# A decoder layer on one core: two groups of expert tiles in place of three, and where finished batches are stored from

### What does this kernel compute?

```python
# x: (16, 256, 128); ctx: (16, 64, 128); mask: (16, 256, 64)
x = x + self_attention(layernorm(x))            # 16 heads of 8
x = x + cross_attention(layernorm(x), ctx, mask)  # 16 heads of 64
h = layernorm(x)
logits = h @ w_router.T                          # 8 experts
top_v, top_i = top_k(logits, 2)
gates = softmax(top_v)
# mixed = sum over the two chosen experts e:
#   gate_e * (gelu(h @ w1[e].T + b1[e]) @ w2[e].T + b2[e])     w1[e]: (512, 128)
return x + mixed
```

### What does the change do?

The groups are of 10 and 6 batches, so 27 + 19 = 46 tiles: 21 beside attention in steps 11 to 15, and 25 late. No batch is combined within the steps; the ten of the first group are combined beside late tiles 30 to 42, the six of the second behind the last tile. Batches of the first group are stored by ScalarE's queue, two tiles after the combine's place; those of the second still by SyncE's. In the late stage SyncE loads six tiles ahead, where it was eight.

```diff
-GROUPS = (8, 5, 3)
+GROUPS = (10, 6)
-BESIDE = {9: 5, 10: 5, 11: 5, 12: 4, 13: 4, 14: 6, 15: 6}
+BESIDE = {11: 3, 12: 4, 13: 4, 14: 5, 15: 5}
 NL = 2 * NW
+AHEAD = NL - 2
-COMBINED = {14: (0, 1, 2), 15: (3, 4, 5), 16: (6, 7)}
-COMBINED_LATE = {43: 8, 45: 9, 47: 10, 49: 11, 51: 12}
+COMBINED = {}
+COMBINED_LATE = {30: 0, 31: 1, 32: 2, 33: 3, 34: 4, 35: 5, 36: 6, 38: 7, 40: 8, 42: 9}
# scalar_program
+        def store_out(b):
+            ac.wait_ge("combine", b + 1)
+            eng.dma_start(out[b].rearrange("(n p) d -> p n d", p=P), x3_all[:, b, :, :]).then_inc(sem["out"], 16)
             keep_y(t[5])
+            for b in COMBINED.get(j - 1, ()) if j < NB else ():
+                store_out(b)
         first = sum(BESIDE.values())
+        stored = [b for j in COMBINED if j + 1 >= NB for b in COMBINED[j]]
             if t > first:
                 keep_y(t - 1)
+            if t >= first + 2 and stored:
+                store_out(stored.pop(0))
+            if t - 2 in COMBINED_LATE:
+                store_out(COMBINED_LATE[t - 2])
         keep_y(len(TILES) - 1)
+        for t in range(len(TILES) - 2, len(TILES)):
+            if t in COMBINED_LATE:
+                store_out(COMBINED_LATE[t])
# sync_program
-            for b in COMBINED.get(j - 1, ()):
-                store_out(b)
         for t in range(sum(BESIDE.values()), len(TILES)):
-            tile_step(t, NL)
-            if t in COMBINED_LATE:
-                store_out(COMBINED_LATE[t])
+            tile_step(t, AHEAD)
         for b in range(FIRST[-1], NB):
             store_out(b)
```

### What does the profiler show before the change?

The page is one execution under the profiler, slowest core; times in us unless marked ns, Lnnn a source line. Parts: engine busy times, 40 slices in busy tenths (PEclk is TensorE's granted clock), DMA queues, the critical chain, the costliest instruction groups (busy, mean ns, idle before and its releaser), DMA issues.

```text
span 941.2 us, 17244 instructions
## 1 busy us (share of the span) xinstructions
PE 768.4 (82%) x5928; PEld 540.4 (57%) x5928; DVE 565.2 (60%) x1206; ACT 460.4 (49%) x850; POOL 434.1 (46%) x556
## 2 busy tenths in 40 slices
PE   4477879898898897887989898989898787478790
PEld 3453355656455454454567675757576676367680
DVE  7565775787878877867865656474754342333331
ACT  1135554463654644525466767575757253134350
POOL 1111443556665676664635343344444463724315
PEclk9687887898999977958899999999999977879895
DMA  3375563654657625515484656665235545547622
GB/s 137 78 205 146 154 163 116 173 137 150 154 164 178 149 76 128 112 56 121 144 240 154 170 181 158 193 146 178 78 125 174 180 140 158 155 146 218 197 75 56
DMA packets 138421, 137.90 MB, mean 147 GB/s; under 512 B 16542, under 2 KB 113838, under 8 KB 138334
## 3 DMA queue, kind: packets, MB, share of 16 engines
q1 hardware_dynamic: 118958, 121.06, 46.3%
q0 software_dynamic: 4096, 8.40, 2.9%
q10 hardware_dynamic: 15280, 7.34, 2.7%
HBM read 85.92 MB, written 50.44 MB: 145 GB/s over the span
## 4 chain that ended last, share of the span: by engine, by line
PE 62%; DVE 16%; ACT 6%; issue 6%; DMA 3%; SPq 3%; another core or an unknown queue 2%; ACTq 1%; POOL 1%; POOLq 0%; DVEq 0%
PE small L646 12%; PE small L577 7%; PE sums L496 6%; DVE max_a L1140 5%; PE small L563 5%; PE big L483 4%; PE big L345 4%; PE big L347 3%; PE big L346 3%; PE sums L345 2%; PE small L644 2%; PE sums L346 2%; PE sums L347 2%; PE big L459 2%
## 5 line engine op out<-in xcount | busy, mean ns | idle before, releaser
L1140 DVE TENSOR_REDUCE max_a<-big 128x4 f32<-128x1024 f32 x106 | 125.7, 1217 | 71.5 <-PE big L459 71.5
L845 ACT ACTIVATE probs<-big 128x1024 f32<-128x1024 f32 x114 | 110.7, 1028 | 39.8 <-PE big L483 37.2
L1579 POOL DMA_INDIRECT fold_gh<-y_dram,y_slots x64 | 66.6, 1040 | 103.5 <-DMA y_dram<-key_or_y 50.1
L646 PE MATMUL small<-setup_or_hidden 128*128 128x128 f32 x720 | 112.5, 303 | 0.0
L646 PEld LDWEIGHTS small<-setup_or_hidden 128*128 128x128 f32 x720 | 94.6, 205 | 6.5
L1521 POOL TENSOR_TENSOR a_lo<-buffer,a_hi 128x1024 fp32r<-128x1024 f32 x16 | 37.8, 2364 | 119.6 <-ACT a_hi L796 119.6
L496 PE MATMUL sums<-probs,v_cols 128*32 128x256 f32 x1024 | 84.6, 404 | 9.4 <-ACT probs L845 5.0
L1569 POOL DMA_INDIRECT xs_dram<-xn,slots x64 | 65.0, 1016 | 58.9 <-DVE slots L1301 41.5
L1536 POOL TENSOR_TENSOR buffer<-buffer,max_b 128x1024 f32<-128x1024 f32 x32 | 60.8, 1900 | 63.9 <-DVE max_b L1221 63.9
L563 PE MATMUL small<-ident,buffer 128*128 128x128 f32 x256 | 47.8, 341 | 23.7 <-DVE x2t_lo L1207 15.0
L577 PE MATMUL small<-buffer 128*128 128x128 f32 x512 | 65.2, 289 | 0.0
(11 more groups left out here) (289 smaller groups left out, 1871.5 us busy)
## 6 DMA issues: line engine op xcount, KB each, us to landing
fold_gh<-w_dram SPq DMA_DIRECT2D x35, 512.0 KB
setup_or_hidden<-w SPq DMA_DIRECT2D x45, 258.0 KB
buffer<-a_all SPq DMA_DIRECT2D x16, 512.0 KB, 4.6
buffer<-u_all SPq DMA_DIRECT2D x16, 512.0 KB
u_all<-buffer SPq DMA_DIRECT2D x30, 256.0 KB, 3.2
y_dram<-key_or_y ACTq DMA_DIRECT2D x53, 128.0 KB
parts_dram<-parts SPq DMA_DIRECT2D x32, 192.0 KB, 2.4
q_stack<-parts_dram SPq DMA_DIRECT2D x32, 192.0 KB, 4.6
```

The costliest lines, as they stand in the source:

```text
L646: last = eng.matmul(ps[:, m * D:(m + 1) * D], hidden[t % 2][:, f, m * P:(m + 1) * P], w2_of(t)[:, f * D:(f + 1) * D], start=False, stop=(f ...
L845: eng.activation(probs[u % NPROB][:, :, :].rearrange("p h s -> p (h s)"), big.at("key", b, u)[:, :], ACT.Exp, scale=SCALE_A).then_inc(sem[ ...
L1140: eng.tensor_reduce(max_a[:, m, h0:h0 + 4].rearrange("p (a half) -> p half a", half=2), big.at("max", b, u)[:, :].rearrange("p (half a t) ...
L1579: eng.indirect_dma_start(yb[b % 2][:, at, :], None, y_dram[GROUP_OF[b]], bass.IndirectOffsetOnAxis(ap=y_slots[:, b, at:at + 1], axis=0), b ...
```

### How long did it take before?

| what | value |
|---|---|
| median of 3 runs | 944.06 us (942.41 to 961.99) |
| the profiled execution: own time, span | 942.93 us, 941.2 us |
| busy: TensorE, VectorE, ScalarE, GpSimd | 768.4, 565.2, 460.4, 434.1 us |
| one gather of GpSimd (L1579), mean of 64 | 1040 ns |
| one scatter of GpSimd (L1569), mean of 64 | 1016 ns |
| moved by DMA | 137.90 MB, 147 GB/s |

### What was expected?

TensorE was taken to bound the kernel while attention and experts share it, and late. Savings of 24, 5, 12 and 8 us against costs of 29, 5 and 15 us summed to 0: 944 us, range 924 to 964.

### What happened to the run time?

The kernel now needs 1.4% more time.

| | before | changed |
|---|---|---|
| median, lowest, highest of ten runs (us) | 946.82, 938.02, 1018.33 | 962.76, 949.38, 971.58 |
| the profiled execution: own time, span | 942.93, 941.2 | 974.33, 972.5 |
| expert tiles beside attention + late | 35 + 18 | 21 + 25 |
| batches gathered behind the last tile | 3 | 6 |

The ratio is 1.0144, 95% interval 1.0087 to 1.0200: the change made the kernel slower, by about 1.4%. A second set of ten runs on another occasion, beside nineteen of before, gave 1.0049 (0.9971 to 1.0128), so that set alone does not show a difference. Medians here are of all runs, while a ratio compares only the fast ones, and both profiled executions of the changed kernel (974.33 and 963.75 us) are slow ones. The stages of the first profile are set beside those of the second.

What follows compares the result with a forecast made beforehand.

Steps and rivals of the forecast that it cites:

- Twelve tiles fewer in steps 9 to 11: Beside attention in batch steps 9 to 11: twelve expert tiles removed at about 2 us each, as TensorE has idle time; -24 us.
- Steps 14 and 15: Last batch steps beside attention: two tiles fewer, -5 us; combining of eight batches leaves the steps where TensorE is busy, -12 us.
- Seven more late tiles: Late stage, after attention: seven added expert tiles at 4.13 us each; +29 us.
- Gathers at one batch per tile: Beside late tiles: ten batches gathered, GpSimd's four gathers costing as much as a tile, each waiting for a combine; +5 us.
- The path to 974 us: Gathers hold VectorE at 7 us a batch over ten batches, tail likewise: 974 us; slower by over 2% had chance 0.24.
- Load waits caused by SyncE's waits for finished batches: Late stage: these waits for loads go away; -8 us, called the least certain term.
- Three more batches behind the last tile: Tail: six batches instead of three gathered and combined with nothing hiding them, about 5 us each; +15 us.

### Why was the prediction wrong: where the expected balance broke?

The main cause of the outcome: behind batch 10 the regrouping gained 59 us in the steps and lost 58 to 66 in the late stage and the tail. Of the 41 to 50 us by which the late stage grew, about 28 are seven more tiles. The other 13 to 22 come from the indirect gathers of ten batches, up to sixteen in one unbroken run, beside which TensorE, SyncE and ScalarE stall. They cost this stage 26 to 35 us, where the gathers of five batches cost 13 before: it took 123.8 to 132.5 us with them, 97.6 us without them, and 104.4 us when they were spread with short pauses. Those pauses brought the kernel from 963.6 to 936.2 us, below the 950.6 of before in the same set of runs, so with most of this cost gone the regrouping is no longer slower. The tail took the other 16. Another 22 to 24 us of the two profiles were lost ahead of batch 10, at a lower granted clock, and for these no cause is shown.

The forecast was no change, 944 us between 924 and 964. The median came to 962.76 us, inside the range, but the kernel is slower by more than its uncertainty (ratio 1.0144, 1.0087 to 1.0200), which the forecast did not say. That gains and losses behind batch 10 still cancelled is luck: the forecast had 49 us of each, the savings came 10 us larger and the costs 9 to 17. Point by point:

- *Twelve tiles fewer in steps 9 to 11 save about 2 us each, 24 us, as TensorE idles there anyway.* Right in kind: those steps to batch 15 took 209.4 us for 238.4, thus 29, or 2.4 a tile. The rows of before had said as much: five periods of 46 to 48 us less 36.0 each, over 22 tiles (by the lists of tiles it is 23), are 2.2 to 2.7 us a tile, rounded down to 2. Part of the saving was paid in clock: granted 0.91 in that stretch for 1.00 before, with TensorE busy 88% of it for 93%. The granted clock fell the same way in the late stage: 1.00 while TensorE was busy all the time, 0.50 (1.2 in place of 2.4 GHz) between 840 and 852 us, after TensorE had been busy for 1.21 of the four microseconds before. The Trainium skill, "TensorE: Matmul & The Clock Gate", "What's actually happening", lists these two levels, 1.2 GHz when idle and 2.4 GHz when busy; the rows agree.
- *Steps 14 and 15 save 5 us by two tiles and 12 us since no batch is combined there.* This was the first mis-sized term: 30 us came from this stretch (124.5 to 94.2). With the gathers of eight batches left out of the kernel before and all else kept, 21 us went away. The prediction took the 12 us that TensorE idles between 750 and 800 us as the combining's price. Of these, 3.6 and 5.3 us stand in the later half of two runs of eight indirect DMAs (744.93 to 755, and 773.29 to 783.7), and in the second VectorE is idle as well. A later gap of 9.7 us is a wait for VectorE, of which 7.7 us stayed without the gathers.
- *Seven more late tiles cost 4.13 us each, 29 us.* Right: without gathers a late tile costs 4.07 us, 28 for seven.
- *Gathers at one batch per tile cost 5 us more in the late stage, as GpSimd's pace nearly matches a tile's.* This is the step that failed. The prediction took the gathers as work of GpSimd alone, and checked only whether its pace keeps up. They cost the others 26 to 35 us, against 13 in the shorter late stage before (82.4 us less 17 x 4.07), thus 13 to 22 more. The path to 974 us that the prediction gave as its strongest rival, gathers that hold up VectorE, isn't what happened either: in the stalled 58 us VectorE was busy for 18 and waited 36.5 us for ScalarE.
- *Load waits caused by SyncE's waits for finished batches go, 8 us.* Wrong: with the stores in SyncE's list and loads eight ahead again, SyncE waited 6.1 us for finished batches in the late stage, and stage for stage the kernel took the same time (late stage 123.5 us). The longest stall of the late stage before, 8.5 us behind 867.8, lies in a run of twelve gathers that starts at 858.7.
- *Three more batches behind the last tile cost 15 us, about 5 each.* Right: 16.

The stretches behind batch 10 sum to 467 to 476 us after and 469.0 before, thus -2 to +7. The rest of the slowdown in the profiles, 22 to 24 us, stands ahead of it, nearly all ahead of step 9, where the work is the same: batch 8's self-attention was evicted at 391 us at a granted clock of 0.86 before, and at 398 to 416 us at 0.79 to 0.85 in six profiles of kernels with two groups, against 391 and 396 us in the two with three. TensorE was busy for 340.0 us there in the first profile of the changed kernel and for 316.6 before, for as many matmuls. No run isolated whether the grouping or chance sets this clock; it stays open.

The causes that are shown: gathers, not late tiles or bytes, cost the late stage its time, and pauses between them remove most of it. Plain DMAs from GpSimd in the gathers' places cost it nothing (97.5 us), but they also took half as long each and came eight in a row at most, so that the indirect form by itself isn't shown to be the cause. How the gathers hold up the others is open. Matmuls without any wait, SyncE's issues and ScalarE slow down together and recover with the last gather, which suggests something that all queues share, such as the supply of instructions. The Trainium skill, "Runtime: NRT & Kernel Launch", "Instruction fetch mechanics", says that each sequencer fetches its instructions over a DMA queue of its own while it runs, and takes the cost as mostly hidden. The first profile of the changed kernel records such packets (0.74 MB on one queue), and they speak against this explanation: those of 16 KB took 1.03 us at 835.3 and 1.02 us at 873.9 in the stalled stretch, against 0.88 to 1.69 elsewhere, and between the two TensorE crawled on until 849 with none under way on that queue.

### What carries over to other kernels?

Moving work from a stage where it fills idle time to one where it stands alone is to be priced at the full cost there, and the savings at the marginal cost: 2.4 us against 4.1 us a tile here. Price indirect DMAs by what the other engines do while they are issued, not by GpSimd's own time, and keep long runs of them from lying beside dense work: pauses of 1.3 to 4.2 us between fours brought 27 us back. When several engines go slow at once with "issue" and "an unknown queue" as the cause, look at what GpSimd does in the same microseconds, and at whether another engine is busy: a gap of TensorE beside a run of gathers can still be a wait for VectorE.

### What did the runs show of the hardware?

- Long runs of indirect DMAs of 128 rows of 512 bytes, one every 1.31 us, slow the issue on TensorE from one matmul in 0.12 us to one in 0.7 to 2.1 us, and a tile's four issues on SyncE from under 3 us to over 8. In the late stages the stall set in with the fifth to ninth of a run (in the first profile at about 833 us for a run begun at 825.2, at 860 for 853.2 and at 881 for 869.5, in the second at 828.6 for 823.0). Single groups of four with pauses of 1.3 us or more do so little: TensorE idled 5.4 of 70 us. Plain DMAs of the same size from GpSimd, 0.54 us each and at most eight in a row, didn't do it at all, even with the DMA engines at 0.94 busy and 280 GB/s.
- The busy time of a gather on GpSimd (1.01 us) isn't its transfer: behind a batch's last gather the chain shows another 2.5 us of DMA before VectorE starts (2.54 us at 924.47 in the kernel before). The Trainium skill, "Perfetto Trace Analysis", "DMA Instruction — SWDGE (GPSIMD)", says that the profiler's end of such an instruction marks the descriptors written and not the data moved; the trace agrees.
- A stall costs twice: behind the 13.9 us wait the granted clock was 0.50, and eight matmuls of the second layer took 2.01 us in place of 1.09 until it rose again. The windows of the first profile of the changed kernel show the fall:

```profile
828.00:832.00 4.00, 3.70 (x31) 3.41 (x30) 0.00 (x0) 0.69 (x3) 3.09 (x4) 1.00 0.80 236
...
836.00:840.00 4.00, 1.21 (x4) 0.66 (x3) 1.26 (x4) 0.00 (x0) 3.08 (x4) 0.80 0.29 82
840.00:844.00 4.00, 1.03 (x4) 0.86 (x3) 0.00 (x0) 0.00 (x0) 3.09 (x4) 0.50 0.39 117
```
